# silu(z) behind the next xsd on POOL, xs between the halves of L times G, D times x in y_direct

### What does this kernel compute?

```python
zxbcdt = hidden_states @ in_proj_w.T          # gate z, x, B, C, dt
xBC = silu(conv(x, B, C) + conv_b)            # 4 taps along the tokens
D_res = D * x
xs = x * dt                                   # then cut into chunks
L = exp(segment_sum(A * dt))
G = C @ B                                     # per chunk and group
Y_diag = (G * L) @ xs                         # within a chunk
states = B @ (decay_states * xs)              # per chunk
Y_off = C @ new_states * state_decay          # carried across chunks
y = Y_diag + Y_off + D_res
y = y * silu(gate)
y = y * rsqrt(mean(y * y over the group) + EPS) * norm_w
return y @ out_proj_w.T
```

### What does the change do?

- ScalarE no longer writes D times x into yt; `y_direct` on VectorE multiplies xT by D and adds pd in one instruction. It waits for the product with silu(z) of the tile before (y_ok).
- tanh of x goes to a tile of its own, thx (it shares memory with y_lo), ahead of the exponential of e2.
- VectorE makes xs between head 0 and head 1 of L times G, and `y_direct` comes ahead of silu of z, silu of x and `y_carried`.
- POOL's `gated` is split: `summed` (yt plus e2) stays, then comes the next tile's xsd, and then the product with silu of z.

Left out of the diff are the start of the kernel, semaphore names, and a wait in `split_base`.

```diff
...
         e2 = sb("e2", [P, CH, P], stack=mix)
         y = sb("y", [P, TPG, TOK], stack=mix)
         y_hi = sb("y_hi", [P, 2, TPG, P], F32R, stack=mix)
+        early = ExitStack()
+        thx = sb("thx", [P, TOK], stack=early)
+        early.close()
         y_lo = sb("y_lo", [P, 2, TPG, P], F32R, stack=mix)
         wo_hi = sb("wo_hi", [P, TPG, HID], F32R, stack=mix)
         wo_lo = sb("wo_lo", [P, TPG, HID], F32R, stack=mix)
...
                 e.activation(u[:, :].rearrange("p (b t) -> p b t", b=BATCH), pz[:, :, :], ACT.Identity,
                              bias=convc[:, ds(g, 1), TAPS], scale=convc[:, ds(g, 1), TAPS - 1]).then_inc(tap0c, 1)
 
-            def tanh_x(m, n, n_g):
+            def tanh_x(m, q=None):
                 e.wait_ge(taps, done(3 * (m + 1)))
-                e.wait_ge(pe_t, done(n))
-                e.wait_ge(pe_g, done(n_g))
-                e.activation(xT[:, :], u[:, :], ACT.Tanh).then_inc(th_x, 1)
+                e.wait_ge(x_ok, done(m))
+                if q is not None:
+                    e.wait_ge(pe_out, done(q))
+                e.activation(thx[:, :], u[:, :], ACT.Tanh).then_inc(th_x, 1)
 
             def tanh_c(g):
                 e.wait_ge(tapsc, done(3 * (g + 1)))
...
             def decay_start(n):
                 e.wait_ge(s_e2, 16 * HPT * (n + 1))
                 e.activation(e2[:, :, :], e2[:, :, :], ACT.Exp).then_inc(e2_ok, 1)
-
-            def skip(n, m):
-
-                e.wait_ge(x_ok, done(m + 1))
-                e.wait_ge(y_ok, done(n))
-                e.activation(yt[:, :], xT[:, :], ACT.Copy, scale=D_sb[:, ds(n, 1)]).then_inc(y_skip, 1)
 
             def wo_split(n, k):
                 e.wait_ge(s_wo, 16 * (n + 1))
...
                     m, n = m0 + 1 + j, n0 + j
                     first_tap(m, g + 1)
                     split_x(m + 1)
-                    skip(n - 1, m - 1)
                     wo_split(n - 1, j - 1)
+                    tanh_x(m)
                     decay_start(n - 1)
-                    tanh_x(m, n, g + 1)
                     split_z(m + 1)
                     tanh_z(m, j, g * CH)
                     decay_args(n)
...
                     first_tap(m, g + 1)
                 if not last:
                     split_x(m + 1)
-                skip(n - 1, m - 1)
                 wo_split(n - 1, TPG - 1)
                 decay_start(n - 1)
                 if not last:
-                    tanh_x(m, n, g + 1)
+                    tanh_x(m)
                     split_z(m + 1)
                 prepare_early(g * CH, n - 1)
                 if last:
...
                 if not last:
                     split_z(m + 2)
                     tanh_z(m + 1, 0, (g + 1) * CH)
-                    tanh_x(m + 1, n, g + 2)
+                    tanh_x(m + 1, (g + 1) * CH - 1)
 
             with e.Fori(0, GROUPS - 1) as g:
                 group(g, False)
...
                 e.wait_ge(tap0c, done(g + 1))
                 add_taps(pz, lambda i: convc[:, ds(g, 1), i], tapsc, 3 * g, which)
 
-            def silu_x(m):
+            def silu_x(m, n):
                 e.wait_ge(th_x, done(m + 1))
-                e.scalar_tensor_tensor(xT[:, :], xT[:, :], 1.0, u[:, :], ALU.add, ALU.mult).then_inc(x_ok, 1)
+                e.wait_ge(pe_t, done(n))
+                e.wait_ge(y_diag, done(n))
+                e.scalar_tensor_tensor(xT[:, :], thx[:, :], 1.0, u[:, :], ALU.add, ALU.mult).then_inc(x_ok, 1)
 
             def silu_c(g):
                 e.wait_ge(th_c, done(g + 1))
...
                 e.tensor_copy(B_tok[:, :, :, :],
                               pw[:, :, :].rearrange("p (b c) n -> p b c n", b=BATCH)[:, :, 0:NST, :]).then_inc(btok_ok, 1)
 
-            def times_g(n, g):
+            def times_g(n, g, hs=range(HPT)):
                 e.wait_ge(g_ok, done(g + 1))
-                for h in range(HPT):
+                for h in hs:
                     e.wait_ge(l_ok, done(HPT * n + h + 1))
                     e.tensor_tensor(L[:, h, :, :], L[:, h, :, :], G[:, :, :], ALU.mult).then_inc(gl_ok, 1)
 
...
             def y_direct(n):
 
                 e.wait_ge(pe_diag, done(n + 1))
-                e.wait_ge(y_skip, done(n + 1))
-                e.tensor_tensor(yt[:, :], yt[:, :], pd[:, :, :].rearrange("p c n -> p (c n)"), ALU.add).then_inc(y_diag, 1)
+                e.wait_ge(y_ok, done(n))
+                e.scalar_tensor_tensor(yt[:, :], xT[:, :], D_sb[:, ds(n, 1)], pd[:, :, :].rearrange("p c n -> p (c n)"),
+                                       ALU.mult, ALU.add).then_inc(y_diag, 1)
 
             def y_carried(n):
                 e.wait_ge(pe_off, done(n + 1))
...
                 e.wait_ge(gl_ok, done(n0 * HPT))
                 e.tensor_tensor(G[:, :, :], pw[:, :, :], triu.unsqueeze(1).to_broadcast([P, CH, P]),
                                 ALU.mult).then_inc(g_ok, 1)
-                silu_x(m0 + 1)
+                silu_x(m0 + 1, n0)
                 with e.Fori(1, TPG) as j:
                     m, n = m0 + 1 + j, n0 + j - 1
-                    times_g(n, g)
+                    times_g(n, g, (0,))
                     x_dt(n)
+                    times_g(n, g, (1,))
                     taps_x(m)
                     recur(n)
-                    silu_x(m)
+                    y_direct(n)
                     silu_z(n + 1, j)
+                    silu_x(m, n + 1)
                     y_carried(n)
-                    y_direct(n)
                 m, n = m0 + TPG + 1, n0 + TPG - 1
                 if last:
                     x_dt(n)
...
                 e.tensor_tensor(w_exp[:, :, :], Ab[:, :, P - 1::P].rearrange("p h c -> p c h"), a_col[:, :, :],
                                 ALU.subtract).then_inc(wexp_ok, 1)
 
-            def gated(n, k):
+            def summed(n):
 
                 e.wait_ge(y_diag, done(n + 1))
                 e.wait_ge(e2_off, done(n + 1))
...
                 e.tensor_tensor(yk, yk, ev, ALU.add).then_inc(y_add, 1)
                 e.wait_ge(y_add, done(n + 1))
                 e.sem_inc(e2_free, 1)
+
+            def gated(n, k):
+                e.wait_ge(y_add, done(n + 1))
                 e.wait_ge(z_ok, done(n + 1))
                 e.tensor_tensor(y[:, ds(k, 1), :], y[:, ds(k, 1), :], yt[:, :].unsqueeze(1), ALU.mult).then_inc(y_ok, 1)
 
...
             def group(g, last):
                 m0, n0 = g * (TPG + 1), g * TPG
                 low_z(m0 + 2)
-                with e.Fori(1, TPG) as j:
+                x_decayed(e, n0)
+
+                def tile(j, decayed=True):
                     m, n = m0 + 1 + j, n0 + j
-                    x_decayed(e, n - 1)
                     low_x(m + 1)
                     exponents(n)
                     low_z(m + 1)
                     low_o(n - 1, j - 1)
+                    summed(n - 1)
+                    if decayed:
+                        x_decayed(e, n)
                     gated(n - 1, j - 1)
+
+                if last:
+                    with e.Fori(1, TPG - 1) as j:
+                        tile(j)
+                    tile(TPG - 1, False)
+                else:
+                    with e.Fori(1, TPG) as j:
+                        tile(j)
                 m, n = m0 + TPG + 1, n0 + TPG
                 if not last:
-                    x_decayed(e, n - 1)
                     low_x(m + 1)
                     low_z(m + 1)
                     exponents(n)
```

More of the change, by code:

```diff
@@ L207, in build @@
         e2_ok = sem("e2_ready")
-        y_skip = sem("y_skip_written")
         yhi_ok = sem("y_hi_ready")
@@ L718, in _ @@
             for s in (h_hi_ok, wdt_hi_ok, wx_hi_ok, wz_hi_ok, wo_scaled, wo_hi_ok, dt_exp, a_exp, tap0, tap0c, th_x, th_c,
-                      th_z, l_relu, l_ok, dec_ok, wst_ok, e2_ok, y_skip, yhi_ok, yhi_early, ysq_ok, m_xhi, m_bhi, m_fhi, m_hi1, m_hi3, m_hi2, m_th, m_ghi):
+                      th_z, l_relu, l_ok, dec_ok, wst_ok, e2_ok, yhi_ok, yhi_early, ysq_ok, m_xhi, m_bhi, m_fhi, m_hi1, m_hi3, m_hi2, m_th, m_ghi):
                 e.sem_inc(s, 1)
@@ L820, in split_base @@
                 e.wait_ge(pe_t, done(TILES))
-                e.wait_ge(y_skip, done(TILES))
+                e.wait_ge(y_diag, done(TILES))
                 e.activation(base[:, :], base_raw[:, :], ACT.Copy).then_inc(m_bhi, 1)
@@ L858, in _ @@
             first_tap(0, 0)
-            tanh_x(0, 0, 0)
+            tanh_x(0)
             first_tap_c(0)
@@ L865, in _ @@
             tanh_z(1, 0, 0)
-            tanh_x(1, 0, 1)
+            tanh_x(1)
             decay_args(0)
@@ L1158, in _ @@
             e.tensor_copy(a_tok[:, :, :], pw[:, :, :]).then_inc(dt_cp, 1)
-            silu_x(0)
+            silu_x(0, 0)
             taps_c(0)
```

### What does the profiler show before the change?

How to read it: one execution, slowest core, us unless ns; L and a number is a source line. 1 busy time by engine, 2 the same in 40 slices (tenths; PEclk the granted TensorE clock), 3 DMA queues, 4 the chain that set the end, 5 groups by cost and what they waited for, 6 DMA issues and landing times.

```text
span 1940.0 us, 33260 instructions
## 1 busy us (share of the span) xinstructions
PE 1792.6 (92%) x10359; PEld 1486.4 (77%) x10359; DVE 1506.6 (78%) x1505; ACT 1150.4 (59%) x2125; POOL 786.9 (41%) x696
## 2 busy tenths in 40 slices
PE   5998999899998999899989999999989998699998
PEld 4777787778877787778777877778777877578877
DVE  7888868887887868886898688886888688884444
ACT  2687737773777547773878377654777377632221
POOL 1365215541555135531664155513553165333310
PEclk8999999999999999999999999999999999899999
DMA  4334214330434033411433043403342143302210
GB/s 143 120 122 122 66 44 132 111 114 5 133 100 143 19 91 107 137 65 43 130 113 114 5 134 112 132 16 92 115 128 65 44 136 108 96 11 72 77 32 38
DMA packets 68294, 173.98 MB, mean 90 GB/s; under 512 B 9168, under 2 KB 20720, under 8 KB 60080
## 3 DMA queue, kind: packets, MB, share of 16 engines
q1 hardware_dynamic: 68272, 173.69, 29.7%
HBM read 171.04 MB, written 2.62 MB: 90 GB/s over the span
## 4 chain that ended last, share of the span: by engine, by line
PE 38%; issue 22%; DVE 15%; ACT 10%; DMA 7%; POOL 6%; DVEq 1%; SPq 1%; ACTq 1%; POOLq 0%
DMA e<-acum_scr 7%; ACT L L769 4%; PE pd L538 4%; PE pd L540 4%; PE pd L539 4%; DVE u L989 3%; PE px L439 3%; PE px L441 3%; PE px L440 3%; POOL yt L1402 3%; PE pz L439 3%; PE pz L440 3%; PE pz L441 3%; PE pw L504 2%; DVE ysum L1097 2%
## 5 line engine op out<-in xcount | busy, mean ns | idle before, releaser
L1023 DVE TENSOR_TENSOR L<-L,G 128x1024 f32<-128x1024 f32 x128 | 272.3, 2166 | 117.9 <-ACT L L781 117.9
L769 ACT ACTIVATE L<-Ab,a_col 128x128 f32<-128x128 f32 x1024 | 306.4, 390 | 13.1 <-POOL a_col L1389 8.8
L989 DVE SCALAR_TENSOR_TENSOR u<-px,convx,u 128x1022 f32<-128x1022 f32 (+2 forms) x216 | 275.3, 1274 | 19.1 <-DVE u L989 9.9
L439 PE MATMUL pz<-hT_hi,wz_hi 128*128 128x512 f32 (+1 forms) x664 | 274.2, 413 | 0.9 <-DVE u L989 0.9
L439 PE MATMUL px<-hT_hi,wx_hi 128*128 128x512 f32 (+1 forms) x664 | 267.8, 403 | 0.9 <-DVE u L989 0.8
L441 PE MATMUL pz<-hT_hi,wz_lo 128*128 128x512 f32 (+1 forms) x664 | 261.4, 394 | 0.0
L441 PE MATMUL px<-hT_hi,wx_lo 128*128 128x512 f32 (+1 forms) x664 | 261.3, 393 | 0.0
L440 PE MATMUL pz<-hT_lo,wz_hi 128*128 128x512 f32 (+1 forms) x664 | 260.2, 392 | 0.0
L440 PE MATMUL px<-hT_lo,wx_hi 128*128 128x512 f32 (+1 forms) x664 | 259.9, 391 | 0.0
L1379 POOL TENSOR_TENSOR wz_lo<-wz_raw,wz_hi 128x512 fp32r<-128x512 f32 x73 | 116.2, 1592 | 258.4 <-ACT wz_hi L730 258.4
L538 PE MATMUL pd<-wo_hi,y_hi 128*128 128x512 f32 x512 | 204.5, 399 | 2.1 <-DVE y_lo L1085 2.1
(11 more groups left out here) (167 smaller groups left out, 3798.6 us busy)
## 6 DMA issues: line engine op xcount, KB each, us to landing
Ab<-acum_scr SPq DMA_DIRECT2D x64, 1024.0 KB, 8.5
e<-acum_scr SPq DMA_DIRECT2D x128, 256.0 KB, 7.3
wx_raw<-in_wpair SPq DMA_DIRECT2D x73, 256.0 KB, 3.0
wz_raw<-in_wpair SPq DMA_DIRECT2D x73, 256.0 KB, 3.1
wo_raw<-in_wo SPq DMA_DIRECT2D x64, 256.0 KB, 2.6
wx_raw<-in_w1T SPq DMA_DIRECT2D x10, 256.0 KB, 2.9
wz_raw<-in_w3T SPq DMA_DIRECT2D x10, 256.0 KB, 2.9
wo_raw<-in_w2T SPq DMA_DIRECT2D x10, 256.0 KB, 2.9
```

Of the source, the lines that this page charges most:

```text
L439: e.matmul(ps[0:rows, b, :], w_hi[:, k, 0:rows], hT_hi[:, k, t], start=(k == 0), stop=False)
L769: a = e.activation(L[:, h, c, :], Ab[:, h, c * P:(c + 1) * P], ACT.Relu, bias=a_col[:, c, h:h + 1], scale=-1.0)
L989: e.scalar_tensor_tensor(u3[:, :, back:LEN], ps[:, :, 0:LEN - back], w(TAPS - 1 - back), u3[:, :, back:LEN], ALU.mult, ALU.add).then_inc(s ...
L1023: e.tensor_tensor(L[:, h, :, :], L[:, h, :, :], G[:, :, :], ALU.mult).then_inc(gl_ok, 1)
```

### How long did it take before?

| what | value |
|---|---|
| time, median of 3 (lowest to highest) | 1940.11 us (1937.33 to 1944.26) |
| profiled execution, span | 1940.0 us |
| mean granted TensorE clock | 0.985 of full |
| PE busy | 1792.6 us, 92% |
| DVE (VectorE) busy | 1506.6 us, 78% |
| ACT (ScalarE) busy | 1150.4 us, 59% |
| POOL busy | 786.9 us, 41% |
| the 16 DMA engines, hardware queue | 29.7% |

### What was predicted before the run?

The prediction took TensorE to bound the tile loop, with 87.9 us of waits for xsd. It summed 1940 - 88 + 17 = 1869, said 1868 us, and expected 1845 to 1905 us 8 times in 10.

### Faster or slower?

Faster: a run takes 4.4% less time than it did.

The changed kernel takes 1857.59 us (median of 4 runs, 1845.05 to 1866.71) against 1942.18 us before on the same chip (1937.33 to 1946.04): a ratio of 0.956, 95% interval 0.951 to 0.961. The profiled execution took 1857.63 us, with a span of 1855.8 us and a mean granted TensorE clock of 0.987 (0.985 before).

What follows compares the result with a forecast made beforehand.

Steps and rivals of the forecast that it cites:

- xsd is late because POOL's product slows L by G: On VectorE: POOL's product with silu of z stretches two products of L by G from 2.35 to 4.32 us.
- xs one product sooner is worth about 1.18 us a turn: On VectorE: xs starts one product of L by G, about 1.18 us, sooner, within some 3.1 us in all.
- xsd may lose about a microsecond to the second product: On POOL: xsd, beside VectorE's second product of L by G, may lose about a microsecond; some 2 us remain.
- Taking away the wait for xsd is enough, and the ring through e2 gives back 0.3 us a turn: In the tile loop: nearly all 87.9 us of TensorE's waiting can go; e2's reload ring returns about 0.3 us a turn.
- silu of z and silu of x ahead of the carried part lengthen that ring: Way to the other side, ring through e2: 0.3 us more each turn than before, 1957 us; slower given 0.06.
- 17 us given back: Ring through e2's load, close behind the xsd wait: 0.3 us in each of 56 turns, 17 us off the gain.

### Why was the prediction right?

It was right in direction, in size (1868 us said, 1857.59 us measured) and in one of two causes. The other, without which the first brought only 14 us, it had on the wrong side of the sum; that the size came out all the same is luck.

**The main cause.** In the kernel before, two rings (chains of waits that come back to their own start one turn later) ran side by side, both near its turn of 18.7 us, while TensorE's own work is 16.68 us a turn; the change cuts both, and the turn falls to 16.93 us. One ring goes through L by G, slowed by POOL's product with silu of z running beside it, then xs, the taps, tanh of x and the next exponents. The other goes through the load of e2, its exponential, tanh of z, the carried part, y_direct and POOL's sum, which frees e2's buffer. In the trace of the kernel before, the taps of the first ring came last in 19 of 56 turns, and in 33 tanh of x began 0.3 us or more after them, held by the exponential of e2.

Curing one ring was not enough in the runs made. With POOL's product left out of the kernel before, the time fell by 0.9% only, to 1926.35 us, and ScalarE waited 232.2 us for e2. With everything of the change but the new place of that product and of xs, it rose by 1.0%, to 1958.70 us, with L by G slowed as before. With the product left out and y_direct moved ahead of the silus, it fell to 1844.77 us.

Two things stay open. y_direct moved alone in the kernel before was not run. And the move shortened the turn by more than y_direct's own 1.14 us; e2's load got shorter as well (7.5 us in the median with the product left out, 6.4 in the changed kernel), and without the product another path, through ScalarE's exponents and the load of Ab that is issued ahead of e2, was as long as the one through y_direct. That moving y_direct frees this ring is shown; by which of these steps is not.

- *xsd is late because POOL's product slows L by G: right.* L by G took 2166 ns in the mean before and 1221 ns after, TensorE's wait for xsd went from 87.9 to 3.3 us, and in the changed kernel with only the product put back ahead of xsd the time went from 1857.59 to 1902.58 us. With that product running beside both, L by G was held there and xs kept its 1.22 us. The Trainium skill's page "GPSIMD Engine Reference", section "Specifications", says that POOL shares its SBUF interfaces with VectorE and contends with VectorE instructions that have two SBUF inputs; the trace agrees: L by G, which took 2.31 us there, has both inputs in SBUF, and xs, with its 1.22 us, has one in PSUM.
- *xs one product sooner is worth about 1.18 us a turn: wrong for the whole change.* With xs put back behind both products, the changed kernel takes 1846.91 us, no slower. xs does come sooner, but xsd then runs into the second product and loses 0.93 us (2.54 against 1.61), and what is left is slack. The step pays only while POOL's product stands ahead of xsd: 56 us there, about half of it by the clock.
- *xsd may lose about a microsecond to the second product: right*, 0.93 us.
- *Taking away the wait for xsd is enough, and the ring through e2 gives back 0.3 us a turn: this step failed.* A wait of 87.9 us can't be booked as a gain until the next limit is known, and here it was known to be near: with the product left out of the kernel before, the ring through e2 held five of the seven turns of the fifth group at 18.5 to 19.7 us, and only 14 of the 88 us came (1940.58, the kernel before beside that run, less 1926.35). The prediction named the load in that ring (10.2 us from POOL's sum to ScalarE's start), and did not add up the ring.
- *silu of z and silu of x ahead of the carried part lengthen that ring (the prediction's way to a slower kernel, 1957 us): wrong.* In the kernel before they stood ahead of it already; what changed is that y_direct left the ring, and tanh of x with it. Moving y_direct is worth about 80 us with the product left out; tanh of x isn't what did it, as the exponential of e2 put back ahead of it left the time at 1864.55 us.
- *17 us given back: too much.* Of the 87.9 us, 3.3 us stayed as a wait for xsd, and a new wait for the state S cost 8.3 us: 11.6 us in all.
- *TensorE's clock: not in the sum.* In 6 of the 56 turns before, a wait for xsd of 2.1 to 3.2 us was followed by a lowered clock, and TensorE needed some 1.5 us more in such a turn, by an estimate 9 us of the gain; after the change no turn has one.

The result agrees with the prediction's sum because the ring that it underrated was cut by a part of the change, y_direct's new place, that it gave no price.

### What carries over to other kernels?

When a loop's turn is longer than its busiest engine's work, walk every ring that comes back to its own start, through single buffers and their loads too, and add each up. Where two take turns at arriving last, as the taps and the load of e2 did here, look for a cut in both before booking a wait as a gain. Take out of a ring whatever needs not be in it, such as an instruction between a consumer and the release of its buffer, before trying to make its parts faster. An elementwise product on POOL cost VectorE nothing here where VectorE worked from PSUM beside it (the taps took 1277 ns in the mean beside it, 1274 ns before); that is the place to look for first.

### What did the runs show of the hardware?

POOL and VectorE did not share the slowdown: whichever came second was held for the rest of the other's instruction. In the changed kernel with only the product put back ahead of xsd, POOL's product began at 907.41, 0.1 us behind L by G: the product took 3.40 us instead of 2.38 and L by G kept 1.23 us; the next L by G, begun at 909.58 inside the product, took 2.31 us, about what was left of the product (1.23 us, to 910.81) and its own 1.2 us. In the changed kernel xsd, begun 0.16 us behind L by G, was the one that lost. So the order of arrival, by a tenth of a microsecond, decided which engine paid.

TensorE's clock fell behind some of its longest waits in the loop. In one turn of the kernel before, TensorE stood still for 2.99 us for xsd; the states' product behind that wait took 2.24 us instead of 1.60, the granted clock was 0.92 in the mean of that turn, so part of it at the lower of its two levels (1.2 and 2.4 GHz), and TensorE was busy for 18.51 us instead of 17.0. So such a wait cost more than its own length.
